# Two cross-attention layers and an MLP on eight cores: early transfers and orders redone, value weights moved in SBUF

## The diff under test

The transfers of the context and of x move from SyncE's queue to ScalarE's, in place of a small transfer into a tile `touch` that is gone. On SyncE the rows come second and their store ahead of the parameters; `COPIES` goes from 16 to 4, and partition p reads copy p mod 4 where it read copy p // 8. The lists of steps differ in their first third: nine fillers for six, layer 0's keys ahead of the context's transposes, the rows first on GpSimd, and some lo parts moved between VectorE and GpSimd. Spaces between tiles change: the value weights begin 368 bytes past a multiple of 512 instead of 112, so they stand 448 bytes behind ctxT modulo 512 (before 192); the MLP's activations `gs` move by 256 bytes too, so their distance from the value slots stays 192. Total SBUF is the same.

```diff
-COPIES = 16
+COPIES = 4
-APART = 48
+GS_AT = 112
 ORDER = {
     "tensor":
-        fill 6, context, l0_keys, fill 4, l0_values, l0_queries 0, l0_queries 1, k 0, l0_scores 0, l0_scores
+        fill 9, l0_keys, context, fill 4, l0_queries 0, l0_values, l0_queries 1, k 0, l0_scores 0,
...
-        transposes 0, v 4, values 0, q 4, k 9, q 5, scores 3, transposes 1, v 5, v 6, q 6, q 7, scores 4,
-        transposes 2, values 1, k 10, transposes 3, scores 5, v 7, values 2, outputs 0, outputs 1,
+        v 3, k 8, scores 2, transposes 0, v 4, scores 3, k 9, q 4, transposes 1, values 0, q 5, v 5,
+        v 6, q 6, scores 4, transposes 2, q 7, k 10, values 1, transposes 3, scores 5, v 7, values
     "scalar":
-        context, l0_keys, split_hi first 0, l0_values, l0_queries 0, l0_queries 1, split_hi first 1, k 0,
-        split_hi k 1, l0_exps 0, k 1, l0_exps 1, split_hi k 2, k 2, l0_transposes 0, split_hi k 3,
+        l0_keys, context, split_hi first 0, l0_queries 0, l0_queries 1, split_hi first 1, l0_values,
+        k 0, split_hi k 1, l0_exps 0, k 1, l0_exps 1, split_hi k 2, k 2, split_hi k 3, l0_transposes
...
     "vector":
-        context, l0_keys, l0_queries 0, l0_queries 1, l0_max 0, l0_max 1, split_lo k 1, l0_norm 0, l0_norm
-        1, split_lo k 2, l0_out 0, stats 0 0, l0_out 1, stats 0 1, xn 0 0, split_lo v 0, xn 0 1, norm_out 0
+        l0_keys, context, split_lo first 0, l0_queries 0, l0_queries 1, split_lo first 1, l0_max 0,
+        l0_max 1, split_lo k 1, l0_norm 0, l0_norm 1, split_lo k 2, l0_out 0, l0_out 1, stats 0 0,
...
     "gpsimd":
-        split_lo first 0, rows, split_lo first 1, bq, split_lo k 3, rstd 0 0, rstd 0 1, split_lo q 0,
-        split_lo v 1, key_column 0, key_column 1, key_column 2, split_lo k 5, key_column 3, key_column 4,
-        split_lo k 4, key_column 5, key_column 6, split_lo q 3, split_lo o 0, split_lo k 6, split_lo o 1,
+        rows, split_lo k 3, key_column 0, bq, key_column 1, rstd 0 0, rstd 0 1, split_lo q 0,
+        split_lo v 1, key_column 2, key_column 3, split_lo q 1, key_column 4, key_column 5, split_lo
+        k 5, key_column 6, split_lo v 3, split_lo q 3, split_lo o 0, split_lo o 2, split_lo k 6,
...
     "sync":
-        ctx, l0w, first, x, rows, load k 0, load k 1, load k 2, prm, store_rows, load k 3, load v 0, load q
-        0, load v 1, row 0, load q 1, load k 4, load k 5, row 1, load v 2, load q 2, load q 3, load v 3, row
-        2, load k 6, load o 0, load v 4, load q 4, row 3, load o 2, load o 3, load v 5, load o 1, load q 5,
+        l0w, rows, first, load k 0, load k 1, store_rows, prm, load k 2, load k 3, load v 0, row 0,
+        load q 0, load v 1, load k 4, load q 1, load v 2, row 1, load k 5, load q 2, load q 3, load
+        v 3, row 2, load k 6, load o 0, load v 4, load q 4, row 3, load o 2, load o 3, load v 5,
...
         for kind, n in SLOTS.items():
-            if kind == "v":
-                sb("space_before_wv", [P, 2 * APART])
+            if kind in ("v", "o"):
+                sb(f"space_before_w{kind}", [P, 32 if kind == "v" else 64])
             W[kind] = hi_lo(f"w{kind}", [P, n, PIECE])
         bvd = sb("bv_less_bias_v", [P, ROWS, HG * K])
         bq_scaled = sb("bq_scaled", [P, SETS, HG])
+        sb("space_before_ctxT", [P, 48])
-        touch = sb("touch", [P, 16])
-        sb("space_before_ctxT", [P, 32])
-        gs = [... [:, APART:APART + B * F] ...]
+        gs = [... [:, GS_AT:GS_AT + B * F] ...]
@@ row
-  sp.dma_start(bvd[:, n % ROWS, :], bvd_dram[:, n, :].unsqueeze(1).to_broadcast([COPIES, P // COPIES, HG * K]))
+  sp.dma_start(bvd[:, n % ROWS, :], bvd_dram[:, n, :].unsqueeze(0).to_broadcast([P // COPIES, COPIES, HG * K]))
@@ scalar
-                act.dma_start(touch[:, :], w_all[1, 0, :, 0:16]).then_inc(touched, 16)
+                act.dma_start(cin[:, :, :], ctx_in.rearrange("b p d -> p b d")).then_inc(in_loaded["ctx"], 16)
+                act.dma_start(x[:, :, :], x_in.rearrange("b p d -> p b d")).then_inc(in_loaded["x"], 16)
```

More of the change, by code:

```diff
@@ L75 @@
     "tensor": """
-        fill 6, context, l0_keys, fill 4, l0_values, l0_queries 0, l0_queries 1, k 0, l0_scores 0, l0_scores
-        1, k 1, k 2, k 3, l0_transposes 0, l0_transposes 1, k 4, l0_out 0, l0_out 1, k 5, k 6, k 7, norm_out
-        0 0, norm_out 0 1, v 0, v 1, q 0, q 1, v 2, scores 0, q 2, scores 1, q 3, v 3, k 8, scores 2,
-        transposes 0, v 4, values 0, q 4, k 9, q 5, scores 3, transposes 1, v 5, v 6, q 6, q 7, scores 4,
-        transposes 2, values 1, k 10, transposes 3, scores 5, v 7, values 2, outputs 0, outputs 1,
@@ L81 @@
[L81 to L89, removed]
-    "scalar": """
-        context, l0_keys, split_hi first 0, l0_values, l0_queries 0, l0_queries 1, split_hi first 1, k 0,
-        split_hi k 1, l0_exps 0, k 1, l0_exps 1, split_hi k 2, k 2, l0_transposes 0, split_hi k 3,
[L93 to L106, removed]
@@ L107 @@
-    "vector": """
-        context, l0_keys, l0_queries 0, l0_queries 1, l0_max 0, l0_max 1, split_lo k 1, l0_norm 0, l0_norm
-        1, split_lo k 2, l0_out 0, stats 0 0, l0_out 1, stats 0 1, xn 0 0, split_lo v 0, xn 0 1, norm_out 0
[L110 to L122, removed]
@@ L123 @@
-    "gpsimd": """
-        split_lo first 0, rows, split_lo first 1, bq, split_lo k 3, rstd 0 0, rstd 0 1, split_lo q 0,
-        split_lo v 1, key_column 0, key_column 1, key_column 2, split_lo k 5, key_column 3, key_column 4,
-        split_lo k 4, key_column 5, key_column 6, split_lo q 3, split_lo o 0, split_lo k 6, split_lo o 1,
[L127 to L130, removed]
@@ L131 @@
-    "sync": """
-        ctx, l0w, first, x, rows, load k 0, load k 1, load k 2, prm, store_rows, load k 3, load v 0, load q
-        0, load v 1, row 0, load q 1, load k 4, load k 5, row 1, load v 2, load q 2, load q 3, load v 3, row
-        2, load k 6, load o 0, load v 4, load q 4, row 3, load o 2, load o 3, load v 5, load o 1, load q 5,
-        row 4, row 5, bo, load o 6, load q 6, load k 7, row 6, load o 4, load v 6, load v 7, load q 7, row
-        7, load o 5, load o 7, load v 9, load v 8, fc1w""",
+        fill 9, l0_keys, context, fill 4, l0_queries 0, l0_values, l0_queries 1, k 0, l0_scores 0,
@@ new lines @@
+        l0_scores 1, k 1, k 2, k 3, l0_transposes 0, l0_transposes 1, k 4, l0_out 0, l0_out 1, k 5,
+        k 6, k 7, norm_out 0 0, norm_out 0 1, v 0, v 1, q 0, q 1, v 2, scores 0, q 2, scores 1, q 3,
+        v 3, k 8, scores 2, transposes 0, v 4, scores 3, k 9, q 4, transposes 1, values 0, q 5, v 5,
+        v 6, q 6, scores 4, transposes 2, q 7, k 10, values 1, transposes 3, scores 5, v 7, values
+        2, outputs 0, outputs 1, transposes 4, scores 6, values 3, v 8, v 9, transposes 5, scores 7,
@@ new lines @@
+        outputs 2, values 4, outputs 3, values 5, transposes 6, k 11, values 6, transposes 7,
+        outputs 4, values 7, outputs 5, outputs 6, v 10, outputs 7, k 12, norm_out 1 0, k 13,
+        norm_out 1 1, v 11, k 14, q 8, q 9, q 10, scores 8, k 15, q 11, scores 9, q 12, transposes
+        8, scores 10, q 13, v 12, transposes 9, scores 11, values 8, q 14, q 15, values 9,
+        transposes 10, scores 12, v 13, values 10, scores 13, transposes 11, outputs 8, values 11,
+        transposes 12, outputs 9, scores 14, v 14, outputs 10, scores 15, values 12, transposes 13,
@@ new lines @@
+        outputs 11, values 13, transposes 14, v 15, outputs 12, values 14, transposes 15, outputs
+        13, values 15, outputs 14, norm_out 2 0, outputs 15, fc1 0 0, fc1 0 1, norm_out 2 1, fc2 0 0
+        0, fc2 0 0 1, fc1 1 0, fc1 1 1, fc2 0 1 0, fc2 0 1 1, fc2 1 0 0, fc2 1 0 1, fc2 1 1 0, fc2 1
+        1 1""",
+    "scalar": """
+        l0_keys, context, split_hi first 0, l0_queries 0, l0_queries 1, split_hi first 1, l0_values,
+        k 0, split_hi k 1, l0_exps 0, k 1, l0_exps 1, split_hi k 2, k 2, split_hi k 3, l0_transposes
+        0, l0_transposes 1, k 3, k 4, split_hi v 0, k 5, k 6, split_hi q 0, k 7, norm_hi 0 0,
+        norm_hi 0 1, split_hi v 1, split_hi q 1, split_hi k 4, split_hi v 2, exps 0, exps 1,
+        split_hi q 2, split_hi k 5, norm 0, split_hi v 3, exps 2, k 8, transposes 0, norm 1,
+        split_hi q 3, k 9, norm 2, transposes 1, split_hi o 0, exps 3, split_hi o 2, split_hi k 6,
+        split_hi q 4, split_hi v 4, transposes 2, norm 3, exps 4, transposes 3, ctx_hi 0, ctx_hi 1,
+        exps 5, norm 4, norm 5, split_hi o 1, transposes 4, k 10, split_hi v 5, exps 6, ctx_hi 2,
+        split_hi q 5, split_hi o 3, ctx_hi 3, exps 7, transposes 5, norm 6, ctx_hi 4, norm 7,
+        transposes 6, split_hi k 7, ctx_hi 5, transposes 7, split_hi o 4, ctx_hi 6, ctx_hi 7, k 11,
+        k 12, norm_hi 1 0, k 13, norm_hi 1 1, split_hi v 6, split_hi o 6, k 14, split_hi q 6,
+        split_hi v 7, exps 8, k 15, norm 8, exps 9, split_hi q 7, norm 9, transposes 8, exps 10,
+        split_hi o 5, transposes 9, exps 11, ctx_hi 8, norm 10, norm 11, transposes 10, exps 12,
```

(46 more changed lines are left out.)

## What the kernel has to compute

```python
# layer 0, per batch entry: x1 = x, x2 = context, both 128 x 256
q, k, v = Wq x1 + bq, Wk x2 + bk, Wv x2 + bv           # q and k have 16 rows, v has 128
x = v @ softmax(q^T k)^T + x1
# twice, with own weights: 16 heads of 128
h  = layer_norm(x) * scale + offset
qh, kh, vh = h @ wq + bq, ctx @ wk + bk, ctx @ wv + bv
kh, vh = concat(kh, bias_k), concat(vh, bias_v)        # one more key and value
x  = x + softmax(qh kh^T / sqrt(128)) vh @ wo + bo
# MLP
h = layer_norm(x) * scale + offset
x = x + gelu(h @ w_fc1 + b_fc1) @ w_fc2 + b_fc2        # 256 -> 1024 -> 256
```

## The kernel as it stood

| | before |
|---|---|
| median of 3 runs | 159.75 us (159.61 to 160.27) |
| the profiled execution | 159.92 us, span 158.1 us (cores 155.7 to 158.1) |
| busy over the span | PE 151.1 (96%), ACT 115.3 (73%), DVE 102.3 (65%), POOL 66.6 (42%) |
| PE busy at 0-10, 10-20, 20-30, 30-40 us | 7.58, 9.95, 8.85, 9.16 us of 10 |
| PE busy at 40 to 140 us | all of it |
| PE busy at 140 to 158 us | 15.53 us of 18 |
| ACT busy at 50-60, 60-70, 70-80 us | 9.79, 9.27, 10.00 us of 10 |
| DMA share at 10-20, 20-30, 30-40 us | 0.79, 0.97, 0.97 |
| granted TensorE clock | 1.00 in every stretch |

### Its profile

One profiled execution on the slowest core, in us unless ns is written; L12 is line 12 of the kernel. 1 busy time (PEld: TensorE's weight loads), 2 busy tenths in 40 slices (PEclk: granted clock), 3 DMA queues, 4 the chain that ended last, 5 costly groups with the idle time before them and its releaser, 6 DMA issues.

```text
span 158.1 us, 3316 instructions; the slowest of 8 cores (155.7 to 158.1 us)
## 1 busy us (share of the span) xinstructions
PE 151.1 (96%) x1174; PEld 143.3 (91%) x1174; DVE 102.3 (65%) x199; ACT 115.3 (73%) x314; POOL 66.6 (42%) x54
## 2 busy tenths in 40 slices
PE   7979979979999999999999999999999999999993
PEld 6669969859999899999999999999999999999992
DVE  0228588767785466946867773469755656776991
ACT  3369586838898998999984075989989898644440
POOL 1063073499100980087991315880600067021900
PEclk9999999999999999999999999999999999999999
DMA  3596799999796168995048400028400001500001
GB/s 104 116 361 126 214 269 272 301 327 269 176 350 179 34 235 109 345 328 183 11 137 298 156 0 4 0 59 339 139 0 0 6 2 37 228 0 4 0 0 66
DMA packets 8167, 22.88 MB, mean 145 GB/s; under 512 B 976, under 2 KB 2512, under 8 KB 8024
## 3 DMA queue, kind: packets, MB, share of 16 engines
q1 hardware_dynamic: 8008, 22.67, 47.0%
q10 hardware_dynamic: 144, 0.01, 0.1%
HBM read 22.15 MB, written 0.52 MB: 143 GB/s over the span
## 4 chain that ended last, share of the span: by engine, by line
PE 76%; DMA 15%; POOL 4%; ACT 1%; issue 1%; SPq 1%; DVE 0%
PE bank L433 19%; PE bank L586 14%; PE bank L421 11%; DMA raw<-w_all 11%; PE bank L552 9%; PE bank L576 9%; PE bank L563 5%; PE bank L613 5%; DMA bv_less_bias_v_rows<-v 4%; PE bank L621 4%; POOL wv_lo L297 1%; POOL kT L378 1%; POOL wk_lo L297 1%; POOL v L385 1%; ACT wv_hi L649 1%
## 5 line engine op out<-in xcount | busy, mean ns | idle before, releaser
L297 POOL TENSOR_TENSOR wo_lo<-raw,wo_hi 128x1024 fp32r<-128x1024 f32 x6 | 14.8, 2466 | 28.4 <-ACT wo_hi L649 28.4
L703 ACT ACTIVATE prob<-bank,nmax 128x129 f32<-128x129 f32 x64 | 22.7, 376 | 4.8 <-DVE nmax L838 4.5
L297 POOL TENSOR_TENSOR wk_lo<-raw,wk_hi 128x1024 fp32r<-128x1024 f32 (+1 forms) x7 | 14.5, 2065 | 14.7 <-ACT wk_hi L649 14.7
L710 ACT ACTIVATE prob<-prob,rinv 128x128 f32<-128x128 f32 x64 | 20.1, 412 | 0.6 <-DVE rinv L845 0.6
L830 DVE SCALAR_TENSOR_TENSOR qT<-bank,bq_scaled 128x512 f32<-128x512 f32 x16 | 11.0, 691 | 11.1 <-PE bank L433 11.1
L297 POOL TENSOR_TENSOR wv_lo<-raw,wv_hi 128x1024 fp32r<-128x1024 f32 x6 | 14.8, 2473 | 7.6 <-ACT wv_hi L649 7.6
L552 PE MATMUL bank<-kT,qT 128*128 128x129 f32 x128 | 17.0, 276 | 0.6 <-POOL kT L378 0.6
L838 DVE TENSOR_REDUCE nmax<-bank 128x2 f32<-128x258 f32 x32 | 12.9, 423 | 7.0 <-PE bank L552 6.7
L576 PE MATMUL bank<-pT,v 128*128 128x128 f32 x128 | 16.9, 274 | 0.0
L552 PEld LDWEIGHTS bank<-kT,qT 128*128 128x128 f32 x128 | 15.6, 191 | 1.0 <-issue 1.0
L576 PEld LDWEIGHTS bank<-pT,v 128*128 128x128 f32 x128 | 15.8, 191 | 0.3
(11 more groups left out here) (103 smaller groups left out, 376.8 us busy)
## 6 DMA issues: line engine op xcount, KB each, us to landing
raw<-w_all SPq DMA_DIRECT2D x33, 512.0 KB, 6.4
bv_less_bias_v<-bv_less_bias_v_rows SPq DMA_DIRECT2D x8, 256.0 KB, 7.5
v<-fc_in SPq DMA_DIRECT2D x1, 1024.0 KB, 4.7
raw<-w_all SPq DMA_DIRECT2D x2, 256.0 KB, 6.6
bo_rows<-bo_all SPq DMA_DIRECT2D x1, 384.0 KB, 7.7
cin<-ctx_in SPq DMA_DIRECT2D x1, 256.0 KB, 3.5
x<-x_in SPq DMA_DIRECT2D x1, 256.0 KB, 6.9
bv_less_bias_v_rows<-v SPq DMA_DIRECT2D x1, 256.0 KB
```

The source lines that it names most:

```text
L297: eng.tensor_tensor(w_lo, src, w_hi.bitcast(f32), ALU.subtract).then_inc(lo_count((kind, n))[0], 1)
L703: last = act.activation(prob[:, u % 2, h, :], score_ps[half][:, j * TS:(j + 1) * TS], ACT.Exp, bias=nmax[:, u % 2, half, j:j + 1], accum_o ...
L710: last = act.activation(prob[:, u % 2, h, 0:P], prob[:, u % 2, h, 0:P], ACT.Copy, scale=rinv[:, u % 2, h:h + 1])
```

## Expected

The prediction took TensorE to bound the kernel from about 35 us on. It summed 159.75 - 2.1 (early waits) + 0.5 (fillers) - 0.4 (placement) = 157.8 us, range 156.5 to 159.5 us.

## Timing with the edit

The edit cost 1.9% of the run time.

| | before | after |
|---|---|---|
| median of 4 runs | 159.68 us | 163.43 us |
| ratio, 95% interval | | 1.0193 [1.0146, 1.024] |
| the profiled execution | 159.92 us, span 158.1 | 163.52 us, span 161.7 |
| spans of the cores | 155.7 to 158.1 us | 156.4 to 161.7 us |

The change made the kernel 1.9% slower; 157.8 us was forecast, with 159.5 us as the upper bound.

A forecast was written before the change was run, and what follows sets the result against it.

The forecast's parts named there:

- From about 35 us on the kernel is bound by TensorE: TensorE busy for all of 40 to 140 us; gains only from its waits before 40 us and the value products' rate.
- the engine that could give the gain back: ScalarE, 10.0 us busy of 10 at 70 to 80 us, could give most of the early gain back.
- The later pieces come some microseconds earlier: Weight transfers: rows second in the queue, subtracted first, a quarter of the bytes stored; later pieces some microseconds earlier.
- TensorE's early waits go, 1.0 + 0.6 + 0.5 = 2.1 us: First 40 us: TensorE's waits for x, late weight pieces and half of a ScalarE copy go, 2.1 us removed.
- The wait for x: Queries of the first attention wait 1.0 us for x; should go as x leaves on ScalarE's queue ahead of the weights.
- The wait for layer 0's copy: First attention's output product waits 1.1 us for a copy by ScalarE; about half expected gone, counted as 0.5 us.
- The wait of 0.6 us for late pieces: First scores wait 0.6 us at the end of a chain of late weight pieces; expected gone.
- Three more fillers cost 0.5 us: Three added fillers, six records, in TensorE's early stretch: about 1 us, partly hidden by the 0.4 us context wait; +0.5 us.
- The placement gives 0.4 us, the sign in doubt: Value products with the value weights' new distance: -0.4 us, sign in doubt, as the rates showed no loss to repair.
- its strongest way to slower: Each of 96 value products about 22 ns longer, ScalarE gives most early gain back: 161.3 us; slower had chance 0.09.

## Review

### Why the prediction was wrong

The main cause: one step moved in ScalarE's list, the rounding of weight piece o 2, which the change put ahead of the splits of k 6, q 4 and v 4 and of norm 3. ScalarE reached it at about 50 us, the piece landed only at 52.8 to 56.0 us by core, and three pieces that were in by then, a copy and norm 3 queued behind. ScalarE stood 3.0 to 5.9 us on every core, TensorE 0.7 to 3.6 us. On the four cores where TensorE stood 2.9 us or more the granted clock then fell to 1.2 GHz, which cost another 1.7 us (cores 0, 4 and 6, a clock of 0.83 over 60 to 70 us) or 2.9 us (core 2, 5.8 us of work at half clock). On the slowest core, core 2, that makes 3.6 + 2.9 = 6.5 us. With that one step put back behind norm 3 (and GpSimd's remainder of the piece behind that of k 6), and everything else of the change kept, the kernel took 157.26 us, 1.6% less than the kernel before, and the same core's span fell from 161.7 to 155.3 us, by 6.4 us.

Two further conditions made the misplaced step so dear.

- The early gain itself. In the kernel before the same step came at 54 to 56 us, and o 2 had landed at 50.2 to 52.4 us. Moving it early there, with the old start and the old loads, brought ScalarE to it at 51.2 to 53.3 us, again without a wait for the transfer, and cost only 0.7%.
- The transfers did not move up with the work. The ring of raw buffers lets piece n go when piece n - 7 has been split. With k 4 and q 1 swapped in the queue, k 6 waits for the remainder of k 4, which is computed only at 37 to 39 us. It left at 38.5 to 39.2 us instead of 33.4 to 35.1, the transfers paused, four pieces then left within 3.7 us, and o 2 behind them took 8.6 to 11.5 us to land where it had taken 6.1 to 9.1. It left 1.2 us later in the mean and landed 3.3 us later. As ScalarE's mean wait was 4.4 us, this is the larger part of it: at the old landing times ScalarE would have stood about 1 us (an estimate from these means). With only that swap undone the kernel took 159.15 us (0.9949 [0.9903, 0.9996] of the kernel before), though ScalarE still waited 1.5 to 3.5 us for o 2; TensorE then stood at most 1.2 us for norm 3.

The two repairs do not add up, since each removes part of the same stall. Not tried: how much of the 157.26 us each early step gives.

The steps of the prediction:

- **From about 35 us on the kernel is bound by TensorE, so only waits in the first 40 us and the rate of the value products can change the time.** This step failed, and it decided the sign. It gives the reordered steps between 35 and 65 us no term, as TensorE was full there before. It was full while ScalarE waited for no piece (on no core at 45 to 75 us). The new order broke that: TensorE stood 0.7 to 3.6 us at 57 to 62 us. The prediction named ScalarE as the engine that could give the gain back, but as a matter of its load (10.0 of 10 us at 70 to 80 us); ScalarE did give it back, by standing still at 50 to 56 us.
- **The later pieces come some microseconds earlier.** This failed too. Only the first ones do. From the ring on, a load leaves when a buffer is free, and the changed order of loads and remainders made k 6 4.4 us and o 2 1.2 us later in the mean.
- **TensorE's early waits go, 1.0 + 0.6 + 0.5 = 2.1 us.** The sum is right: TensorE's idle time in the first 41.5 us fell from 3.7 to 1.6 us in the mean of the cores, by 2.1 us, with the added fillers counted as busy. The terms are less so, and that they add up is in part luck. The wait for x was 1.0 us on the core that was read but between nothing and 2.5 us on the others, 1.5 us in the mean, and is gone on all eight. The wait for layer 0's copy went whole, where half was expected. The wait of 0.6 us for late pieces existed on two cores only. Against these stand new waits for the rounding and the remainder of the first weights, up to 1.3 us on a core.
- **Three more fillers cost 0.5 us.** Not measured alone. In the kernel with the step put back the mean span of the cores is 2.0 us shorter than before (155.1 against 157.1 us), so nothing large is hidden there.
- **The placement gives 0.4 us, the sign in doubt.** It gives nothing that shows: alone in the kernel before it measured 1.0006 [0.997, 1.0043]. That interval is too wide to exclude 0.4 us, but the value products, with medians of 394 to 395 ns against 393 to 397 ns before, leave less than 0.1 us for it. By the Trainium skill, "SBUF — State Buffer", section "Who interferes with whom", TensorE reads the moving operand and the weights through two independent ports; these runs agree as far as the two distances tried here go.

With the step put back the kernel came out at 157.26 us, near the forecast 157.8 us, and that nearness is partly luck as well: the forecast had 0.4 us from the placement, and it read one core. The slowest core gained 2.7 us (158.1 to 155.4 us) where the mean gained 2.0 us, as the spread of the cores shrank from 2.4 to 0.7 us. It had followed the early waits of TensorE: the core with 1.2 us of them at 0 to 50 us took 155.7 us, the one with 5.0 us took 158.1 us. The kernel before also lost clock in places: its core 4 waited 2.1 us for x and then had a clock of 0.83 at 10 to 20 us. In the executions compared with the put-back kernel 22 of its 128 cores have a mean clock under 0.99, of the put-back kernel's 32 none.

The clock's part was not in the prediction either, nor in its strongest way to slower. The rows show it on the core that stood longest: TensorE all but idle from 58 to 61.6 us, the granted clock at 0.50 from about 60.7 to 67.4 us, though TensorE was fully busy from 62 us on. The Trainium skill, "TensorE: Matmul & The Clock Gate", section "What's actually happening", gives 1.2 GHz as the clock after idleness and 2.4 GHz as that of a busy array; the trace agrees. A stall of 3.6 us so cost 6.5 us on core 2, while the stalls of 0.7 to 1.4 us left the clock at 0.998 or more. Between them the outcome varied: in a variant with a stall of 2.3 us on all eight cores, ending at about 44 us, the clock fell on five cores (0.83 over 40 to 50 us) and stayed at 1.00 on three.

### What to carry to other kernels

In a kernel of in-order lists, lay every moved step that waits for a transfer beside the time at which that transfer lands, and ask what ready work lies behind it in the list. When a start gets faster, check for each later load which buffer of the ring it takes over, and when that buffer's last reader runs in the new order. Price a hole in TensorE with the clock that follows it. Read such waits on all cores and not on one, since they differ by core and the slowest core sets the time.

### What else the runs showed of the hardware

When VectorE and GpSimd each subtract two SBUF tiles at the same time, the one that starts second takes longer, by about the overlap. A remainder (fp32, 128 x 1024) has a median of 1.22 us on VectorE and 2.39 us on GpSimd. In a variant of the changed kernel in which VectorE takes the remainder of q 2 early, core 6 shows both orders. VectorE's remainder of v 2 ran from 38.56 us and took 1.22 us; GpSimd's of k 5 started behind it at 38.85 us and took 3.18 us. VectorE's of q 2 then started at 40.29 us, 1.7 us before GpSimd's ended, and took 2.82 us. The other seven cores show the same to 0.02 us. In the changed kernel itself only the first of the two overlaps exists, and GpSimd's remainder of k 5 takes 3.17 to 3.22 us there too. The Trainium skill, "SBUF — State Buffer", section "Who interferes with whom", states that a VectorE instruction with two SBUF inputs contends with a GpSimd instruction that reads SBUF; these rows agree.
